# Cross-attention and mixture-of-experts kernel: scores from operands kept on the chip, one value projection for two batches

## The diff under test

Queries and keys stay on the chip in fp32. GpSimd multiplies each key row with a 0/1 mask (`head_of`), so that one product of 64 rows with 8 x 57 columns gives the scores of eight heads at once; a unit's scores are the bias product and two such fp32 products, one for each batch of the pair. The context comes already transposed from the host, all of it at the start. The values of two batches are projected by one product, and the copies out of PSUM move them between partition halves. The mean of all context rows is a column of the transposed context. The gate's weights come from the gap of the two greatest logits instead of a softmax, one record serves both choices, and rank and dispatch stand one group later in the pipeline. The unrolled pipeline replaces a loop. The expert weights and the clearing of buffers are issued before the pipeline begins. Of the last gather the lower choice is loaded ahead of the upper.

```diff
-        stacks_d = dram("stacks_d", (GROUPS, 2, PRODUCTS, D, GT), bf16)
...
+        ctxT = sb("ctxT", [128, B, PAD])
...
+        queries = [sb(f"queries{i}", [128, GT]) for i in range(2)]
+        keys = sb("keys", [128, GT])
+        head_keys = [sb(f"head_keys{i}", [128, HALF, GT]) for i in range(2)]
+        vals = [sb(f"vals{i}", [128, 2 * GP, HP, VW]) for i in range(2)]
...
         @block.sync
         def _(sp):
-            def load_keys(t):
...
-                if values:
-                    wait(sp, score_d, 4 * g + 4)
-                    sp.wait_ge(parts_out, 16 * STACK_WRITES * (g + 2))
-                    for to, which in ((q6, 0), (k6, 1)):
-                        sp.dma_start(to[:], stacks_d[g + 1, which].rearrange("s (d h) t -> (s d) h t", h=H))\
-                            .then_inc(stacks_in, 16)
...
+            sp.dma_start(xs[:, 0:GP, :], x[:, 0:GP, :]).then_inc(x0_in, 16)
+            sp.dma_start(ctxT[:, 0:2 * GP], ctx_t[:, 0:2 * GP]).then_inc(ctx0_in, 16)
+            sp.dma_start(m8[:], mask).then_inc(mask_in, 16)
+            sp.dma_start(xs[:, GP:, :], x[:, GP:, :]).then_inc(x_in, 16)
+            sp.dma_start(ctxT[:, 2 * GP:], ctx_t[:, 2 * GP:]).then_inc(ctx_in, 16)
+            sp.wait_ge(empties_done, 2)
+            sp.dma_start(slots_d.rearrange("(p a) r -> p a r", p=128), zeros[:]).then_inc(slots_cleared, 16)
+            for k in range(TOP_K):
+                sp.dma_start(choice_v[:, k], chosen[:, 0]).then_inc(choices_cleared, 16)
+            sp.dma_start(b1_s[:], b1).then_inc(wb_in, 16)
+            sp.dma_start(b2_s[:], b2.partition_broadcast(128).rearrange("p (e d) -> p e d", e=E)).then_inc(wb_in, 16)
+            sp.dma_start(w1_s[:], w1v).then_inc(w1_in, 16)
+            sp.dma_start(w2_s[:], w2v).then_inc(w2_in, 16)
+
+            for i in range(RECS):
+                uses = len(range(i, GROUPS, RECS))
+                sp.wait_ge(disp_out[i], 16 * TOP_K * GP * uses)
             for e in range(E):
                 sp.dma_start(xg[:, e], slots_v[e]).then_inc(xg_in[e], 16)
+            sp.wait_ge(comb_out[0], 16 * SLOT_TILES * 4)
+            sp.wait_ge(comb_out[1], 16 * SLOT_TILES * 3)
+            sp.wait_ge(choices_cleared, 16 * TOP_K)
+            sp.dma_start(chosen[:, 0], choice_v[:, 0]).then_inc(lower_in, 16)
+            sp.wait_ge(comb_out[1], 16 * SLOT_TILES * 4)
             for c, (n, size) in enumerate(CHUNKS):
+                sp.dma_start(chosen[:, 1, n:n + size], choice_v[:, 1, n:n + size]).then_inc(upper_in[c], 16)
             for c, (n, size) in enumerate(CHUNKS):
                 sp.wait_ge(out_d, c + 1)
+                sp.dma_start(out[:, n:n + size, :], x2[:, n:n + size, :]).then_inc(out_out, 16)
+            sp.wait_ge(out_out, 16 * len(CHUNKS))
             sp.wait_ge(slots_cleared, 16)
...
         @block.gpsimd
...
+            def mask_keys(t):
+                if t == 0:
+                    pool.wait_ge(heads_done, 1)
+                pool.wait_ge(ring_ev, filled("qk", t))
+                wait(pool, score_d, 4 * (t - 1))
+                gp.tensor_tensor(head_keys[t % 2][:], keys[:].unsqueeze(1).broadcast_to([128, HALF, GT]),
+                                 head_of[:].unsqueeze(2).broadcast_to([128, HALF, GT]), mult)\
+                    .then_inc(head_keys_d, 1)
...
+            def scatter(t, p):
+                if p == 0:
+                    pool.wait_ge(xn2_d, GP * (t + 1))
+                    pool.wait_ge(rec_d, 2 * (t + 1))
+                    pool.wait_ge(slot_d, t + 1)
+                    pool.wait_ge(token_d, t + 1)
+                    hold(pool, passed["pool"])
+                    if t == 0:
+                        pool.wait_ge(slots_cleared, 16)
+                for k in range(TOP_K):
+                    gp.indirect_dma_start(
+                        out=slots_d, out_offset=bass.IndirectOffsetOnAxis(ap=slot_i[t % 2][:, k, p:p + 1], axis=0),
+                        in_=rec[t % RECS][:, p, :], in_offset=None, bounds_check=E * SLOTS - 1,
+                        oob_is_err=False).then_inc(disp_out[t % RECS], 16)
+
+            for g in range(FIRST, LAST):
+                if 0 <= g - 3 < GROUPS:
+                    t = g - 3
+                    wait(pool, disp_out[t % RECS], 16 * TOP_K * GP * (t // RECS))
+                    gp.tensor_copy(rec[t % RECS][:, :, TOKEN], token[:, GP * t:GP * (t + 1)]).then_inc(token_d, 1)
+                    scatter(t, 0)
+                if 0 <= g - 1 < GROUPS:
                     pool.wait_ge(ve2_d, g)
+                    gp.tensor_tensor(rs2[:], ve2[:], minus_half[:, 0:GP], ALU.pow).then_inc(rs2_d, 1)
+                if 0 <= g + 2 < GROUPS:
+                    mask_keys(g + 2)
+                if 0 <= g - 3 < GROUPS:
+                    scatter(g - 3, 1)
+                    if g - 3 < GROUPS - 1:
+                        pool.wait_ge(post_d, posted("rank", g - 3))
+                        for p in range(GP):
+                            pool.wait_ge(earlier_d, GP * (g - 3) + p + 1)
+                            gp.tensor_tensor(earlier[:], earlier[:], taken[:, p, :], add).then_inc(earlier_d, 1)
+                if g == -2:
+                    pool.wait_ge(ve1_d, 2)
+                    gp.tensor_tensor(rs1[:, GP:], ve1[:, GP:], minus_half[:, GP:], ALU.pow).then_inc(rs1_d, 1)
                     means()
+                if g == -1:
+                    pool.wait_ge(x_in, 16)
+                    pool.wait_ge(x0_in, 16)
+                    pool.wait_ge(bo_in, 16)
+                    gp.tensor_tensor(x2[:], xs[:], bo_s[:].unsqueeze(1).broadcast_to([128, PAIRS, D]), add)\
+                        .then_inc(xbo_d, 1)
+                    gp.memset(chosen[:, 0], 0.0).then_inc(empties_done, 1)
+                    gp.memset(zeros[:], 0.0).then_inc(zeros_done, 1)
+                    pool.wait_ge(zeros_done, 1)
+                    gp.memset(zeros[:, :, TOKEN], FAR).then_inc(empties_done, 1)
 
...
         @block.scalar
...
+            def empty_qk(t):
+                if t == 0:
+                    act.wait_ge(bqs_done, 1)
+                    act.wait_ge(keys_clear, 1)
+                act.wait_ge(ring_d, filled("qk", t))
+                wait(act, score_d, 4 * (t - 1))
+                sc.activation(queries[t % 2][:], ring("qk", t)[:, 0:GT], ACT.Identity, bias=bqs[:], scale=SCALE)
+                wait(act, head_keys_d, t)
+                sc.activation(keys[:].rearrange("p (b k) -> p b k", k=PAD)[:, :, 0:S],
+                              ring("qk", t)[:, GT:GT + 2 * GP * S].rearrange("p (b k) -> p b k", k=S), ACT.Identity,
+                              bias=bqk_s[:, 1:2]).then_inc(ring_ev, 1)
+
+            def empty_v(t):
+                if t == 0:
+                    act.wait_ge(vals_clear, 3)
+                act.wait_ge(ring_d, filled("v", t))
+                wait(act, av_d, GP * (t - 1))
+                projected = ring("v", t)[:, 0:GT].rearrange("k (p h two d) -> k p h two d", p=GP, two=2, d=HD)
+                for j in range(2):
+                    for to in range(2):
+                        last = sc.activation(vals[t % 2][PAD * to:PAD * (to + 1), j:2 * GP:2, :,
+                                                         (HD + 1) * to:(HD + 1) * to + HD],
+                                             projected[PAD * j:PAD * (j + 1), :, :, to, :], ACT.Copy)
+                last.then_inc(ring_ev, 1)
...
         @block.vector
...
+            def choose(t):
+                dve.wait_ge(post_d, posted("gate", t))
                 hold(dve, passed["dve"])
                 for p in range(GP):
+                    ve.max(top[:, p, :], gate_p[:, E * p:E * (p + 1)]).then_inc(top_d, 1)
+                dve.wait_ge(top_d, GP * (t + 1))
+                hold(dve, passed["dve"])
+                for p in range(GP):
+                    last = ve.max_index(top_i[:, p, :], top[:, p, :], gate_p[:, E * p:E * (p + 1)])
+                last.then_inc(post_read, 1)
+                wait(dve, ratio_d, t)
+                ve.tensor_tensor(gap[:], top[:, :, 1], top[:, :, 0], sub).then_inc(gap_d, 1)
+                dve.wait_ge(post_read, posted("gate", t))
+                ve.tensor_tensor(onehot[:], expert_no[:].unsqueeze(1).unsqueeze(1).broadcast_to([128, TOP_K, GP, E]),
+                                 top_i[:, :, 0:TOP_K].rearrange("q p k -> q k p").unsqueeze(3)
+                                 .broadcast_to([128, TOP_K, GP, E]), ALU.is_equal).then_inc(route, 1)
...
+            def weigh(t):
+                dve.wait_ge(ratio_d, t + 1)
+                ve.tensor_scalar(den[:], ratio[:], 1.0, None, add).then_inc(route, 1)
+                dve.wait_ge(route, 4 * t + 2)
+                ve.reciprocal(weight[:, 0, :], den[:]).then_inc(route, 1)
+                dve.wait_ge(route, 4 * t + 3)
+                ve.tensor_tensor(weight[:, 1, :], weight[:, 0, :], ratio[:], mult).then_inc(route, 1)
+                dve.wait_ge(route, 4 * t + 4)
```

(231 more changed lines are left out.)

976 lines of the change are left out of this document (307 added, 669 removed).

## The computation

```python
def _L0_xattn_ref(k, q, v, mask, Wk, bk, Wq, bq, Wv, bv, Wo, bo):
    kp = (k @ Wk + bk).reshape(Bn, Tk, H, hd).transpose(0, 2, 1, 3)
    qp = (q @ Wq + bq).reshape(Bn, Tq, H, hd).transpose(0, 2, 1, 3)
    vp = (v @ Wv + bv).reshape(Bn, Tk, H, hd).transpose(0, 2, 1, 3)
    att = jnp.einsum('bhqd,bhkd->bhqk', qp, kp) * (1.0 / jnp.sqrt(jnp.float32(hd)))
    causal = jnp.tril(jnp.ones((Tq, Tk), dtype=bool))
    m = causal[None, None, :, :] & mask[:, None, :, :]
    att = jnp.where(m, att, jnp.float32(-1000000000.0))
    att = jax.nn.softmax(att, axis=-1)
    y = jnp.einsum('bhqk,bhkd->bhqd', att, vp)
    return y.transpose(0, 2, 1, 3).reshape(Bn, Tq, Cn) @ Wo + bo
...
    # experts: softmax gate, the two greatest, a slot for each token in each expert (capacity CAP)
    h = jax.nn.relu(jnp.einsum('ecd,edh->ech', xin, w1) + b1[:, None, :])
    out = jnp.einsum('ech,ehd->ecd', h, w2) + b2[:, None, :]
...
x = x + _L0_xattn_ref(ctx_1024, _layernorm(x, axis=-1), ctx_1024, mask, ...)
x = x + _L0_ffn_ref(_layernorm(x, axis=-1), ...)
```

## Baseline

| | |
|---|---|
| median of three runs | 254.83 us (254.68 to 255.66) |
| profiled execution | 254.83 us, its span 253.2 us |
| busy: TensorE, its weight loads, VectorE, ScalarE, GpSimd | 171.7, 140.3, 122.7, 101.5, 97.7 us |
| TensorE busy and granted clock, 60 to 100 us | 36.9 of 40 us, 0.83 |
| the same, 130 to 160 us | 18.2 of 30 us, 0.56 |
| the same, 176 to 240 us (end of routing, experts) | 43.0 of 64 us, 0.82 |
| 240 us to the end (gather, sum, store) | TensorE idle, DMA 73% busy |

### Its profile

The page is one execution under the profiler, slowest core; times in us unless marked ns, Lnnn a source line. Parts: engine busy times, 40 slices in busy tenths (PEclk is TensorE's granted clock), DMA queues, the critical chain, the costliest instruction groups (busy, mean ns, idle before and its releaser), DMA issues.

```text
span 253.2 us, 5097 instructions
## 1 busy us (share of the span) xinstructions
PE 171.7 (68%) x1706; PEld 140.3 (55%) x1706; DVE 122.7 (48%) x491; ACT 101.5 (40%) x233; POOL 97.7 (39%) x115
## 2 busy tenths in 40 slices
PE   0403589988999979999889039973006999999000
PEld 0202359776786857868588016972004899898000
DVE  5175063566758679595853018243400444554134
ACT  2422616676596946877563003621101222321000
POOL 5743300524156562665616001503450066466400
PEclk9999999998699976999657555555555899999855
DMA  2914747176774736547499656000008011101077
GB/s 58 170 22 132 137 132 137 44 187 179 212 128 125 144 82 170 83 139 133 125 383 294 176 140 252 10 4 2 10 10 192 0 30 33 30 23 41 24 253 223
DMA packets 31224, 29.56 MB, mean 117 GB/s; under 512 B 5529, under 2 KB 26346, under 8 KB 30180
## 3 DMA queue, kind: packets, MB, share of 16 engines
q1 hardware_dynamic: 29412, 27.11, 41.7%
q0 software_dynamic: 1792, 2.20, 3.5%
HBM read 16.59 MB, written 13.81 MB: 120 GB/s over the span
## 4 chain that ended last, share of the span: by engine, by line
PE 37%; DMA 25%; SPq 15%; issue 7%; POOL 6%; ACT 4%; DVE 3%; POOLq 1%; ACTq 0%; DVEq 0%
DMA k<-stacks_d 13%; PE bank L1045 8%; PE bank L1035 7%; SPq L309 7%; PE bank L923 5%; PE bank L911 4%; DMA stacks_d<-parts 4%; PE bank L901 3%; PE bank L897 3%; DMA xs<-x_in 3%; DMA chosen<-choice_d 2%; POOL parts L422 2%; SPq L311 2%; PE bank L953 2%; POOL slots_d L396 2%
## 5 line engine op out<-in xcount | busy, mean ns | idle before, releaser
L396 POOL DMA_INDIRECT slots_d<-rec,slot_i x32 | 31.9, 998 | 24.2 <-DVE slot_i L710 9.9
L923 PEld LDWEIGHTS bank<-vals,probsT 128*64 128x64 f32 x512 | 31.8, 154 | 5.2 <-ACT probsT L471 2.8
L923 PE MATMUL bank<-vals,probsT 128*64 128x18 f32 x512 | 33.4, 224 | 1.4 <-ACT probsT L471 1.4
L446 POOL DMA_INDIRECT choice_d<-ow,dst_i x24 | 22.0, 918 | 29.3 <-DVE ow L868 24.5
L660 DVE TENSOR_REDUCE row_max<-bank 128x8 f32<-128x456 f32 x32 | 20.0, 624 | 23.9 <-PE bank L901 23.5
L897 PE MATMUL bank<-bias,ident_b 128*128 128x512 bf16 (+1 forms) x32 | 16.1, 503 | 16.6 <-DMA k<-stacks_d 16.6
L911 PE MATMUL bank<-ident,probs 128*128 128x128 f32 x128 | 23.6, 331 | 1.4 <-ACT probs L466 1.3
L403 POOL TENSOR_TENSOR rs<-ve,minus_half 128x2 f32<-128x2 f32 x8 | 5.7, 713 | 46.8 <-DVE ve L635 41.8
L1045 PE MATMUL bank<-w_s,hid 128*96 128x128 f32 x192 | 22.6, 275 | 0.0
L1045 PEld LDWEIGHTS bank<-w_s,hid 128*96 128x96 f32 x192 | 21.6, 166 | 0.1
L471 ACT ACTIVATE probsT<-bank 128x512 f32<-128x512 f32 x32 | 17.9, 601 | 8.4 <-PE bank L911 8.4
(11 more groups left out here) (129 smaller groups left out, 303.3 us busy)
## 6 DMA issues: line engine op xcount, KB each, us to landing
stacks_d<-parts SPq DMA_DIRECT2D x40, 128.0 KB
q<-stacks_d SPq DMA_DIRECT2D x8, 384.0 KB, 4.9
k<-stacks_d SPq DMA_DIRECT2D x8, 384.0 KB, 6.6
w_s<-w_in SPq DMA_DIRECT2D x1, 2048.0 KB, 10.4
choice_d<-zeros SPq DMA_DIRECT2D x1, 2048.0 KB, 6.9
chosen<-choice_d SPq DMA_DIRECT2D x4, 512.0 KB, 5.7
slots_d<-zeros SPq DMA_DIRECT2D x1, 1170.0 KB, 4.5
xg<-slots_d SPq DMA_DIRECT2D x8, 146.2 KB, 3.7
```

The source lines that it names most:

```text
L396: gp.indirect_dma_start(out=slots_d, out_offset=bass.IndirectOffsetOnAxis(ap=slot_i[:, k, p:p + 1], axis=0), in_=rec[:, k, p, :], in_offse ...
L446: gp.indirect_dma_start(out=choice_d, out_offset=bass.IndirectOffsetOnAxis(ap=dst_i[i][:, t:t + 1], axis=0), in_=ow[i][:, t, :], in_offset ...
L923: last = mm(av_p[PAD * j:PAD * (j + 1), VW * hp:VW * (hp + 1)], probsT[p][:, hp, PAD * j:PAD * (j + 1)], vals[:, GP * p + j, hp, :], start ...
```

## Expected

The prediction took TensorE to bound the attention stage and transfers the kernel around it. It summed 254.8 - 13 (stall) - 9 (first score) - 6 (groups) - 7 (routing tail) = 219.8 us and forecast 219 us, range 205 to 241.

## Measured

New time over old: 1.139, so slower.

The changed kernel takes 303.66 us in the median of twelve runs (285.99 to 304.57), the kernel before 254.76 us beside it (250.86 to 258.72). Ten of the twelve lie between 299.6 and 304.6 us and two at 286.0 and 289.4 us; the ratio of the least disturbed runs of both kernels is 1.139, with an interval of 1.126 to 1.152. The kernel became slower.

A forecast was written before the change was run, and what follows sets the result against it.

The forecast's parts named there:

- the size of a group: Attention stage: a group, 15.3 us before, was to take 14.5 us with the score pair overlapping, minus 6 us in all.
- strongest way to a slower end: Attention stage: score pairs one after the other and TensorE at a low clock, group 20 us, kernel 263 us; slower 0.04.
- The overlap: Attention blocks: two fp32 score products side by side on their column halves, adding about 0.7 us a group instead of 3.7.
- The start: Before attention: operands kept on chip bring the first score from 32.3 us to an estimated 23 us, minus 9 us.
- the stall: Sync queue: its 13.1 us standstill behind the large transfers goes because these are issued early, minus 13 us.
- The routing tail and the end: After attention: no softmax, one wait for the last records fewer, half the final gather ahead; minus 7 us.
- GpSimd's mask product: GpSimd in attention: a product of 2,048 elements a row, an estimated 4.6 us, leaving GpSimd under TensorE.

The follow-up runs named there:

- run 42: No run number: "in one run 42 us" is a duration, apparently in the run with the exponential ahead of the value copies against the changed kernel, 276.68 us.

## Review

### Why the prediction was wrong

**The main cause: TensorE ran the attention stage at 1.2 GHz.** The granted clock from 75 to 212 us was 0.54, and the stage took 184.2 us where 135.8 us was the time before. Two things keep it there together. With the new score products, fp32 over 64 of 128 rows, the clock comes back late: TensorE is busy without a break for some 19 us before it rises, behind the projections at a group's end. And 3.5 us later an idle stretch of 1.86 us, in which TensorE waits for an exponential queued behind value copies, takes it away again. With the score products over all 128 rows (their scores then mix both halves of the heads), the same columns and nearly the same durations, and that idle stretch left open, the kernel took 256.28 us in place of 303.66 us; the lowest runs were 251.60 and 285.99 us. With the products as they are and the stretch filled with products that nobody reads, it took 262.09 us; with that filler in the middle of the group, 287.27 us. The Trainium skill ("TensorE: Matmul & The Clock Gate", What's actually happening) says that the slow state is the default and activity releases it. The traces agree, with the addition that not all that reads as busy has that effect: the row of busy TensorE shows 93% at a clock of 0.54.

**The step that failed** is the size of a group: "I expect the pair to overlap and a group to take 14.5 us". The estimate took the rate of the kernel before (256 fp32 columns in 0.43 us), read where the clock was 1.00. In the changed kernel they took 1.01 us, and a group 23.5 us (100.27 to 123.73 us); with the idle stretch filled and the clock high they took 0.54 us. Attention came to 184 us, where eight groups of 14.5 us are 116 us: 68 us of the 85 us by which the forecast missed. The prediction named a low clock only together with score products one after the other, as its strongest way to a slower end, with 20 us for a group. The low clock, with the products side by side and the idle stretch, made it 23.5 us, since it lengthens all of TensorE's work and not the scores alone: the products with the values of a block went from 1.05 to 1.83 us. The idle stretch itself, 1.86 us at each of seven group ends, had no term in the sum.

**The overlap was right.** The prediction expected the two score products of a block to run side by side. At the high clock they took 0.91 us from start to start of what follows, where one is an estimated 0.77 us and both in sequence 1.54 us; at the low clock 1.72 us. That agrees with the Trainium skill ("TensorEngine Tiling (Array Packing)", Key Properties): different tiles of the array can load weights and multiply in parallel. And with the idle stretch filled, groups that kept the high clock took 14.3 to 15.7 us. So the arithmetic of the group was about right, for a clock that it didn't get.

**The start and the stall.** The 13.1 us stall of the sync queue is gone, as forecast. The first score comes at 28.0 us, not at 23 us: it stands in TensorE's queue behind the second group's projections, and that group's normalisation waits until 23.9 us for statistics of all fourteen remaining pairs at once.

**The routing tail and the end** together were forecast 7 us shorter. The end came 3.0 us earlier, but the tail became 8.8 us longer, 32.1 us. Rank and dispatch stand one group later, so three groups' records are still to be sent when attention ends, and each round runs through GpSimd's queue. GpSimd, VectorE and TensorE in the kernel after:

```profile
223.12 0.97 POOL L347 DMA_INDIRECT slots_d<-rec,slot_i  x1 [0.30 <-issue]
...
224.11 0.49 POOL L369 TENSOR_TENSOR earlier<-earlier,taken 128x8 bf16<-128x8 bf16 x2
...
224.71 0.17 DVE L667 TENSOR_TENSOR taken<-onehot 128x16 bf16<-128x16 f32 x1 [1.89 <-POOL earlier L369]
...
224.94 0.19 PE L884 MATMUL bank<-taken,before 128*128 128x16 bf16 x1 [4.30 <-DVE taken L667]
```

The running count is added only after a group's scatters, the next group's choice waits for it, and the rank product for that. No run took this apart; it is read from the trace. The tail stays long, at 33.6 us, with all 128 rows and the exponential first.

**GpSimd's mask product** took 3.6 us, not the estimated 4.6 us, and didn't bound a group of the changed kernel. The prediction asked only whether it stays shorter than TensorE's group, and not whom it holds up. With the exponential put ahead of the value copies, an operation of VectorE took 3.17 us beside it, ScalarE's queue stood until that ended, and the next exponential ran so late that TensorE stood idle for 1.3 us at 90.2 us, where it lost the clock again (GpSimd, VectorE, ScalarE and TensorE in that kernel):

```profile
85.80 3.60 POOL L333 TENSOR_TENSOR head_keys<-keys,head_of 128x2048 f32<-128x2048 f32 x1
86.25 3.17 DVE L642 SCALAR_TENSOR_TENSOR nb<-mv,rs 128x2 f32<-128x2 f32 x1
89.46 0.88 ACT L480 ACTIVATE rec<-x,nb,rs 128x128 f32<-128x128 f32 x2 [1.42 <-DVE nb L642]
90.85 0.58 ACT L463 ACTIVATE probs<-probs 128x456 f32<-128x456 f32 x1
91.49 0.66 PE L833 MATMUL bank<-ident,probs 128*128 128x128 f32 x4 [1.29 <-ACT probs L463]
```

No run moved the mask product; this too is read from the trace.

**What stays open:** what would follow if the clock never fell. The nearest run, with all rows and the exponential first, had a clock of 0.88 through attention and took 248.16 us, still 29 us above the forecast; of these some 12 us are the attention stage (127.8 us against 116), 14 us the tail with the end and 5 us the start. And whether it is the 64 rows as such, the row half that blocks take in turn, or the changed values of the scores that holds the clock back was not tried separately.

### What to carry to other kernels

Price a TensorE-bound stage at both clocks, and ask of a change that alters the kind of products and adds an idle stretch per iteration which of the two it will get. A busy row of 93% doesn't answer that: compare the duration of one known product (the same 256 fp32 columns in 0.54 or 1.01 us here). Where a cycle of queues makes TensorE wait once an iteration, look at what stands ahead of the awaited instruction in its own engine's queue.

### What the runs showed of the hardware

- Busy is not the same as raising the clock. A TensorE with score products of 64 rows stayed at the low clock through 19 us (in one run 42 us) without an idle stretch; with the same products over 128 rows, of nearly equal duration, it had the high clock back 3 to 7 us after it fell. With 64 rows that happened too, where products with the values and projections followed the fall (after about 3 and 7 us, with the idle stretch filled).
- Idle stretches of 1.3 and 1.86 us were enough to lose the high clock, some of about 1 us too (ahead of 90.75 us with the idle stretch filled), while others of that length passed.
- The rise isn't the same in each run: two kernels (exponential first; idle stretch filled) did the same on TensorE at the same times up to 48.9 us, and the clock rose at about 75 us in the one and 50 us in the other.
- Products with the values that alternate between the two column halves took 1.83 us at the low and 1.05 us at the high clock, where the kernel before, with one half after the other, took 3.2 and 1.8 us. No run isolated the order.
- A VectorE operation on two columns took 3.17 us beside GpSimd's mask product, and 0.16 us at 210.74 us, where GpSimd was idle. From the timelines of GpSimd and VectorE in the kernel after:

```profile
93.94 3.60 POOL L333 TENSOR_TENSOR head_keys<-keys,head_of 128x2048 f32<-128x2048 f32 x1
```

```profile
94.39 3.17 DVE L642 SCALAR_TENSOR_TENSOR nb<-mv,rs 128x2 f32<-128x2 f32 x1
```

  It ended with the mask product, at 97.5 us. That agrees with the Trainium skill ("SBUF — State Buffer", SBUF: two separate sides), by which the port pair shared by the two engines is locked for a whole instruction by the one that starts first, on VectorE's side for an operation with two inputs from SBUF.
